# Value products of attention issued between a unit's last scores and the last turn of probabilities

## What was changed

On TensorE alone, the value products of an even step are issued after the third part of the scores and before the third part of the turn, instead of behind the whole turn and the other fills. Their waits go with them. No other engine's program changes.

```diff
                     for n in range(3):
                         if u < UNITS:
                             scores(u, n)
+                        if n == 2:
+                            for work, i in fills(u):
+                                if work == "values":
+                                    values(i)
                         if n == 1 and out_of(u) is not None:
                             out_product(out_of(u))
                         turn_probs(u - 2, n)
                     for work, i in fills(u):
-                        if work in work_of:
+                        if work in work_of and work != "values":
                             work_of[work](i)
```

## What the kernel has to compute

```python
q = (rmsnorm(x @ Wq_a, q_a_ln_w) @ Wq_b)         # 32 heads of 128 + 64 (rotary)
compressed, k_pe = split(x @ Wkv_a)              # 64 and 64 wide
kv = rmsnorm(compressed, kv_a_ln_w) @ Wkv_b      # per head: keys 128, values 128
scores = einsum('bhqd,bhkd->bhqk', qf, kf) * scale
scores = where(causal, scores, finfo.min)
probs = softmax(scores, axis=-1)
o = einsum('bhqk,bhkd->bhqd', probs, v)
x = x + o @ Wo
```

## The kernel as it stood

| What | Value |
|---|---|
| Time, median of 3 runs | 909.83 us (909.61 to 910.91) |
| Profiled execution, its own time | 910.27 us |
| Span of its profile | 908.5 us |
| TensorE (PE) busy | 882.2 us, 97% |
| TensorE weight loads busy | 711.5 us, 78% |
| VectorE (DVE) busy | 550.7 us, 61% |
| ScalarE (ACT) busy | 474.7 us, 52% |
| GpSimd (POOL) busy | 243.1 us, 27% |
| Chain that ended last: share of TensorE | 90% |
| In it, value products (L933) | 7% |
| In it, transposes of probabilities (L912) | 7% |

### One profiled run, no edit

How to read it: one execution, slowest core, us unless ns; L and a number is a source line. 1 busy time by engine, 2 the same in 40 slices (tenths; PEclk the granted TensorE clock), 3 DMA queues, 4 the chain that set the end, 5 groups by cost and what they waited for, 6 DMA issues and landing times.

```text
span 908.5 us, 13348 instructions
## 1 busy us (share of the span) xinstructions
PE 882.2 (97%) x4791; PEld 711.5 (78%) x4791; DVE 550.7 (61%) x1511; ACT 474.7 (52%) x1188; POOL 243.1 (27%) x287
## 2 busy tenths in 40 slices
PE   8999999999976999999999999999999999999998
PEld 7788888788765778778787777878777788888886
DVE  7877463444756677777777777777777732232222
ACT  4332223335566888888788788878887210010000
POOL 3003122140413354434534344343531040000000
PEclk9999999999999999999999999999999999999999
DMA  9964311100101110111101110110005930001001
GB/s 302 364 286 198 149 30 47 56 1 1 72 2 47 47 48 1 48 47 48 39 10 47 48 47 7 42 47 27 27 1 205 428 132 1 1 1 46 1 1 46
DMA packets 17361, 68.02 MB, mean 75 GB/s; under 512 B 2128, under 2 KB 3808, under 8 KB 14480
## 3 DMA queue, kind: packets, MB, share of 16 engines
q1 hardware_dynamic: 16880, 66.28, 19.6%
q10 hardware_dynamic: 416, 0.89, 0.3%
HBM read 47.77 MB, written 19.40 MB: 74 GB/s over the span
## 4 chain that ended last, share of the span: by engine, by line
PE 90%; ACT 4%; DVE 3%; issue 1%; DMA 1%; POOL 1%; SPq 0%; ACTq 0%; DVEq 0%; POOLq 0%
PE bank L666 26%; PE bank L689 13%; PE bank L888 13%; PE bank L960 9%; PE bank L933 7%; PE bank L912 7%; PE bank L833 2%; PE bank L854 1%; PE bank L856 1%; PE bank L855 1%; PE bank L853 1%; PE bank L857 1%; PE bank L822 1%; PE bank L732 1%; ACT PR L1225 1%
## 5 line engine op out<-in xcount | busy, mean ns | idle before, releaser
L666 PE MATMUL bank<-XT,W 128*128 128x512 f32 x1056 | 251.1, 391 | 0.7 <-ACT XT L1074 0.6
L666 PEld LDWEIGHTS bank<-XT,W 128*128 128x128 f32 x1056 | 196.6, 188 | 41.5 <-issue 0.8
L1225 ACT ACTIVATE PR<-PR,low 128x512 f32<-128x512 f32 (+3 forms) x256 | 142.4, 557 | 64.1 <-DVE low L1577 63.7
L555 POOL TENSOR_TENSOR QF<-QF,SB 64x512 f32<-64x512 f32 x64 | 81.8, 1279 | 243.5 <-DVE SB L1566 241.0
L1100 ACT ACTIVATE S<-bank 128x512 f32<-128x512 f32 x44 | 26.3, 598 | 193.6 <-PE bank L666 193.6
L1577 DVE CUSTOM_DVE_ANT_0 PR<-bank,mask 128x512 f32<-128x512 f32 (+3 forms) x256 | 115.6, 485 | 19.2 <-PE bank L888 16.6
L1411 DVE TENSOR_TENSOR H<-bank,S 128x512 f32<-128x512 f32 x44 | 30.4, 690 | 150.2 <-PE bank L666 150.2
L689 PE MATMUL bank<-W,HH 128*128 128x512 f32 x352 | 109.8, 393 | 1.2 <-issue 1.2
L912 PE MATMUL bank<-ident,PR 128*128 128x128 f32 x640 | 102.7, 277 | 4.3 <-DVE PR L1588 2.1
L1233 ACT COPY PT<-bank 128x512 f32<-128x512 f32 (+1 forms) x192 | 93.2, 509 | 21.5 <-PE bank L912 20.7
L960 PE MATMUL bank<-WVO,OT 128*128 128x512 f32 x384 | 102.3, 403 | 1.2 <-DVE QF L1564 1.2
(11 more groups left out here) (149 smaller groups left out, 1241.7 us busy)
## 6 DMA issues: line engine op xcount, KB each, us to landing
w_scratch<-W SPq DMA_DIRECT2D x11, 1536.0 KB, 5.4
W<-w_scratch SPq DMA_DIRECT2D x11, 1536.0 KB, 10.7
PV<-in_pair_v SPq DMA_DIRECT2D x16, 576.0 KB, 3.9
WF<-in_ffn_w SPq DMA_DIRECT2D x10, 768.0 KB, 12.6
PQ<-in_pair_q SPq DMA_DIRECT2D x16, 448.0 KB, 4.8
xres<-in_x SPq DMA_DIRECT2D x4, 256.0 KB, 5.9
xres<-in_x SPq DMA_DIRECT2D x1, 1024.0 KB, 15.9
out<-xres SPq DMA_DIRECT2D x1, 1024.0 KB, 4.3
```

What stands on the lines that cost most here:

```text
L555: nc.gpsimd.tensor_tensor(QF[r, h, :], QF[r, h, :], SB2[r, :], ALU.add).then_inc(s_qadd, 1)
L666: mm = pe.matmul(b[:], W[slot(j, n)][:, 2 * i + w, k * P:(k + 1) * P], XT[:, x, k, :], start=((k, w, x) == order[0]), stop=((k, w, x) == o ...
L1225: nc.scalar.activation(PR[u % 4][:, i:i + N], PR[u % 4][:, i:i + N], ACT.Exp, bias=low[:, u % 4, q:q + 1], scale=-1.0, accum_out=sums[:, u ...
```

## Timing with the edit

Run time went up by 1.2%.

| | Before | After |
|---|---|---|
| Time, median | 909.96 us (4 runs) | 920.98 us (4 runs, 920.18 to 921.43) |
| Ratio to before | 1 | 1.0118, 95% interval 1.0101 to 1.0136 |
| Span of the profile | 908.5 us | 918.5 us |
| TensorE busy | 882.2 us | 888.4 us |
| TensorE's share of the chain that ended last | 90% | 76% |

A forecast was written before the change was run, and what follows sets the result against it. The prediction took TensorE to set the pace, with hardly a wait to remove. Added entries and exits of 64-column products, at most 3.2 us and taken as 2.3, gave 912.1 us, with 8 chances in 10 for 909.4 to 914.2.

The forecast's parts named there:

- the costlier neighbours: TensorE, 15 steps with value weights: a second entry and exit between 64 and 128 columns, 0.21 us each, at most 3.2 us.
- No new wait: ScalarE's copy of the last turn and all behind it come up to 2.25 us later, without any new wait.
- part of it would hide: Some of the at most 3.2 us for entries and exits may hide beside short products, so 2.3 us was taken.
- The 14 steps without value weights: TensorE, u = 10 to 62: 64-column entry and exit only move, so their costs sum near zero.
- way to the other side: Entry behind scores and exit into transposes free: 14 steps save 0.09 us each, 908.5 us; faster by over 0.2%: 0.12.

## Review

### Why the prediction was wrong

The prediction was 912.1 us with a range of 909.4 to 914.2; the time was 921.0, above the range. The direction was right, but by the smaller of two causes: the costlier neighbours, which were foreseen, are 4.4 us of the 11.0, and waits that the prediction ruled out are 7.0 us.

**"No new wait" was the step that failed, and it is the main cause.** The prediction said that there was hardly a wait to remove on TensorE (0.2 us over 320 us of attention), which was so. It also said that the last turn, and all that ScalarE lists behind it, would come up to 2.25 us later, and passed over this because scores run ahead of softmax. ScalarE, however, takes its work in order. It now stands in front of the copy of the late turn (idle for 1.10 us in one such step) while exponentials, the queries' casts and the values' copy queue up behind. VectorE waits for that values' copy in front of the next unit's maxima (2.64 us, before 1.43), and so passes the delay back to the next exponentials and copies, until its rotary product empties its bank too late for an output product. That bank had been free 0.9 us early in the kernel before. The chain starts in the steps without value weights: with the values early only in the other even steps no output product waited. The price is 0.43 us in each of 13 steps (every fourth from u = 12 to 60; queries end at u = 59), 5.6 us, and in the last steps two transposes start 0.82 and 0.56 us later than before behind ScalarE's copies, 1.4 us. (The first of the two came as late when the values were early only in the steps with value weights.) The sum is 7.0 us of the 11.0. When only ScalarE's list was reordered, so that the exponentials and the queries' casts go ahead of that copy, the kernel took 914.0 us instead of 921.0: the same 7.0 us. With value products early only in the even steps without value weights, which lead into this chain, it took 917.8 us, and the output products waited in the same 13 steps (0.39 us each). In that kernel the value weights waited too, 0.17 us each, for the bank of the late output product.

**The borders of 64-column products were seen rightly and sized too small.** The prediction priced one more entry and exit in 15 steps at 0.09 and 0.12 us, 3.2 us at most, and took 2.3 us. Measured were 0.29 us per step, 4.4 us, in four distances from start to start. The entry from scores costs 0.08 us in front of the values and 0.06 in the values themselves. The exits cost 0.10 us in the value weights, now in front of scores, and 0.05 in the transposes, now behind values. So a border costs on both of its sides, and the prediction read one side of each: the entry from the product in front of it, the exit from the product behind it. That part of it would hide had no row behind it. With the values early only in these 15 steps the kernel took 915.1 us, 4.9 us over before; with value weights and values side by side again, and no new wait, it fell from 914.0 to 908.2 us. The Trainium skill (TensorEngine Tiling (Array Packing), section "Key Properties") says that a change of the tiling mode, not of the tile, drains TensorE. The traces agree in what they can show: value weights and value products, both of 64 columns, follow each other without loss (0.91 us for four products of 0.23), and a second entry and exit between 64 and 128 columns costs 0.29 us. That TensorE drains there is the page's word; the traces show only the longer distances.

**The 14 steps without value weights** were said to sum to near zero on TensorE, as one entry and one exit only move. They gave back 0.05 us each, 0.7 us: from the start of the two transposes to what follows it is 0.31 us in front of values and 0.19 us behind them, while the entry of the values from scores takes 0.08 us of that back. The prediction's way to the other side had the sign of this right, but its ground, that entry behind scores and exit into transposes are free, was not so.

The terms together are 5.6 + 1.4 + 4.4 - 0.7 = 10.7 us, beside 11.0 us measured. The remaining 0.3 us lie within the scatter of the runs (by the interval of the ratio, the cost is 9.2 to 12.4 us). In the two profiled executions, the time from the first output product to the last group of them grew from 405.11 to 415.47 us, 10.4 us. The terms in that stretch, all but the borders of the first of the 15 steps, sum to the same.

### What to carry to other kernels

Moving work ahead of an instruction delays that instruction, and with it everything that the engine which consumes its result has listed behind the consumer. So follow that in-order list to its next meeting with the busiest engine and compare the delay with the slack there, here 1.5 us of delay at the queries' casts (3.76 us behind the unit's last score product, before 2.28), of which 1.2 reached the rotary product, against 0.9 us of slack. Follow the third engine too, where it waits in its own order for a late result: here VectorE carried the delay from the values' copy to the next unit's exponentials. If the order is to be kept on one engine, change the list on the other too. And keep products of one column width together: count the changes of width per step before and after a reorder, and price each from start to start on both of its sides.

### What the runs showed that was not expected

- The table of waits understates what a late release costs. In two of the steps where the output product waits it is listed as idle for 0.19 and 0.23 us, but it stood 0.35 and 0.40 us farther behind the score product than in the kernel before, since matmuls' ends are modelled and overlap. Start to start is the better ruler.
- A delay of one engine's order surfaced about 9.3 us behind its origin (transposes at 528.11, output product at 537.40), on an instruction that has no operand in common with them: a chain over ScalarE and VectorE, and at its end a bank, tie them.
- What two transposes take depends on what follows: 0.14 us from the first one's start to queries (128 columns), 0.31 us to value products (64 columns), both in the kernel before. And on what stands in front: 0.19 us to scores when they come behind value products.
